# A mixture of experts: the second layer in two bursts of sixteen matmuls per group, with sixteen slots

## The edit

The second layer is issued in the second and the fourth round of a group only, for eight experts at a time: 16 matmuls in a row instead of 8. The tiles `hidden` and `gated` get 16 slots instead of 8, so that eight products can lie there until they are used. The three bias and residual matmuls stay in front of the second layer of expert 0 and move with it.

```diff
-    SLOTS = 8
+    SLOTS = 16
...
                     layers((hid, 2), (gate, 2), (hid, 3), (gate, 3))
-                    for k in range(e, e + QUAD, 2):
-                        second(g, k, p)
+                    if e % (2 * QUAD) == QUAD:
+                        for k in range(e - QUAD, e + QUAD, 2):
+                            second(g, k, p)
```

## What the kernel has to compute

```python
def _L0_ffn_ref(x, gate_w, gate_b, w1, b1, w2, b2, gamma, beta):
    gate_logits = x @ gate_w + gate_b                       # 16 experts
    topk_vals, topk_idx = jax.lax.top_k(gate_logits, K)     # K = 2
    topk_w = jax.nn.softmax(topk_vals, axis=-1)
    h = jax.nn.relu(jnp.einsum('bsh,ehf->bsef', x, w1) + b1)       # 64 -> 128
    expert_out = jnp.einsum('bsef,efh->bseh', h, w2) + b2          # 128 -> 64
    sel = jnp.take_along_axis(expert_out, topk_idx[:, :, :, None], axis=2)
    y = x + jnp.sum(topk_w[..., None] * sel, axis=2)
    # layer norm over y, times gamma, plus beta
...
h = h + _L0_ffn_ref(_layernorm(h, axis=-1), ...)
```

## Baseline

| | before |
|---|---|
| time, median of 3 runs (lowest to highest) | 4809.07 us (4808.55 to 4809.74) |
| profiled execution: its time, its span | 4809.47 us, 4807.7 us |
| busy: TensorE, weight load, VectorE, ScalarE, GpSimd | 95%, 59%, 65%, 45%, 19% |
| stretch 4000 to 4540 us, busy: TensorE, VectorE, ScalarE | 539.92, 427.38, 298.13 us of 540 |
| granted clock of TensorE in that stretch | 1.00 of full speed |

### One profiled run, no edit

How to read it: one execution, slowest core, us unless ns; L and a number is a source line. 1 busy time by engine, 2 the same in 40 slices (tenths; PEclk the granted TensorE clock), 3 DMA queues, 4 the chain that set the end, 5 groups by cost and what they waited for, 6 DMA issues and landing times. The chain is left out here.

```text
span 4807.7 us, 79602 instructions
## 1 busy us (share of the span) xinstructions
PE 4577.8 (95%) x22413; PEld 2814.1 (59%) x22413; DVE 3104.4 (65%) x6733; ACT 2178.8 (45%) x3219; POOL 934.9 (19%) x1501
## 2 busy tenths in 40 slices
PE   3279999999999999999999999997999999999999
PEld 2246666666666666666666666664555555555555
DVE  8855555555555555555555555554878787777776
ACT  1044444444444444444444444444555555555554
POOL 0011111111111111111111110000333333333333
PEclk7679999999999999999999999998999999999999
DMA  3000000000000000000000000001000000000000
GB/s 74 8 3 0 0 1 0 0 0 0 0 0 0 0 0 0 0 0 0 0 0 0 0 0 0 0 0 23 6 7 5 7 5 5 7 5 7 5 5 8
DMA packets 60221, 21.94 MB, mean 5 GB/s; under 512 B 51664, under 2 KB 59984, under 8 KB 59984
## 3 DMA queue, kind: packets, MB, share of 16 engines
q1 hardware_dynamic: 59704, 21.47, 2.1%
q10 hardware_dynamic: 480, 0.00, 0.0%
HBM read 12.82 MB, written 8.65 MB: 4 GB/s over the span
## 5 line engine op out<-in xcount | busy, mean ns | idle before, releaser
L635 ACT ACTIVATE probs<-scores 128x768 f32<-128x768 f32 (+1 forms) x1496 | 1166.0, 792 | 1662.6 <-PE scores L753 1615.4
L884 DVE TENSOR_REDUCE maxima<-tops 128x1 f32<-128x512 f32 x2112 | 1368.5, 687 | 484.4 <-PE tops L712 479.8
L764 PE MATMUL turned<-probs,values 128*64 128x384 f32 x5808 | 1139.2, 499 | 0.0
L751 PE MATMUL scores<-query,keys 100*128 (+1 forms) x2904 | 1011.2, 348 | 0.7 <-issue 0.7
L753 PE MATMUL scores<-query,keys 128*128 (+1 forms) x2904 | 986.1, 340 | 0.0
L712 PE MATMUL tops<-keys,next_q 100*128 100x512 f32 (+1 forms) x2376 | 945.0, 416 | 3.1 <-DVE maxima L884 2.4
L1172 ACT ACTIVATE hidden<-ps_hid,b 128x512 f32<-128x512 f32 x1056 | 703.8, 686 | 536.2 <-PE ps_hid L1227 491.9
L1395 DVE TENSOR_TENSOR gated<-hidden,ps_gate 128x512 f32<-128x512 f32 x1056 | 684.5, 684 | 108.8 <-PE ps_gate L1234 82.4
L712 PEld LDWEIGHTS tops<-keys,next_q 100*128 100x128 f32 x2376 | 442.1, 190 | 370.2 <-DVE maxima L884 265.3
L764 PEld LDWEIGHTS turned<-probs,values 128*64 128x64 f32 x5808 | 358.4, 136 | 471.9 <-issue 390.6
L751 PEld LDWEIGHTS scores<-query,keys 100*128 100x128 f32 x2904 | 551.4, 190 | 129.2 <-issue 73.3
(11 more groups left out here) (145 smaller groups left out, 3298.4 us busy)
## 6 DMA issues: line engine op xcount, KB each, us to landing
out<-result SPq DMA_DIRECT2D x66, 128.0 KB, 2.0
tokens<-in_x SPq DMA_DIRECT2D x8, 256.0 KB, 5.0
w_raw<-in_L_ffn_w SPq DMA_DIRECT2D x2, 512.0 KB, 6.0
pick_raw<-in_pick SPq DMA_DIRECT2D x1, 1024.0 KB, 9.6
waves_q<-in_waves_k SPq DMA_DIRECT2D x1, 594.0 KB
waves_q<-in_waves_q SPq DMA_DIRECT2D x1, 594.0 KB
w<-in_L_ffn_w SPq DMA_DIRECT2D x1, 512.0 KB, 7.9
residual<-in_txt SPq DMA_DIRECT2D x8, 32.0 KB, 2.7
```

The costliest lines, as they stand in the source:

```text
L635: nc.scalar.activation(probs[:, prob_slot(u), 0:k, :], scores[score_slot(u)][:, 0:k, 0:CHUNK], ACT.Exp).then_inc(S["p_done"], 1)
L751: nc.tensor.matmul(scores[score_slot(u)][:, i, 0:CHUNK], keys1[0:E1, cols], query1[0:E1, at], start=True, stop=False)
L764: mm = nc.tensor.matmul(acc[i * CH:(i + 1) * CH, 0:CHUNK], values[:, p, t, :], probs[:, prob_slot(u), i, :], start=(u == 0), stop=(t >= TI ...
L884: ins = nc.vector.tensor_reduce(maxima[:, t, j:j + 1], tops[k % 2][:, :], AX.X, ALU.max)
```

## Measured

New time over old: 1.0043, so close to no change.

The changed kernel takes 4829.73 us (median of 6 runs, 4828.89 to 4831.24) against 4808.94 us before on the same chip (4808.55 to 4809.74): ratio 1.0043, 95% interval 1.003 to 1.0056. It is slower by 20.8 us, and the interval leaves out 1.

A forecast was written before the change was run, and what follows sets the result against it. The prediction took TensorE's issue plus its waits as the bound: per group 0.72 us of new wait less 0.40 us saved gives 0.3 us, in 65 groups about 19 us slower, so 4828 us, range 4800 to 4850.

The forecast's parts named there:

- Step 1: TensorE entering and leaving second-layer bursts: about 0.20 us per burst, two fewer save 0.40 us per group, 26 us in all.
- Step 2: First half of a group: gate 10 waits for VectorE's product of expert 6, which can't move forward, about 0.72 us.
- Step 3: Second half of a group: little new waiting, as the products of experts 12 to 15 keep ahead; no size given.
- The way to the other side: Product of expert 6 comes earlier or later slack absorbs the wait: 26 us kept, about 4783 us; faster by over 0.2%: 0.16.
- TensorE is never idle for long: Experts stage: matmuls stand back to back, about 0.233 us apart, so time is what TensorE issues plus any wait.

The follow-up runs named there:

- the control: Next group's transposes moved in front of the second burst, with four bursts and sixteen slots, against the kernel before: 4791.4 us, ratio 0.9962.

## Looking back

### Why the prediction was right in its time, and wrong in two of its terms

**The main cause.** The change makes TensorE wait more than it saves, and the kernel takes 20.8 us longer. Putting the second layer's bursts together saves about 0.63 us per group: with relu and product cut to a quarter of their columns, so that TensorE hardly had to wait for either, two bursts took 4757.13 us and four took 4797.89 us, 40.8 us apart. But in the full kernel TensorE now runs through the hidden layers and gates of eight experts without the burst that used to give ScalarE and VectorE time to catch up. Against the light kernel with the same bursts the changed kernel loses 4829.7 - 4757.1 = 72.6 us, the kernel before only 4809.6 - 4797.9 = 11.7 us: the full relu and product cost 60.9 us more with two bursts. That 60.9 and 40.8 us leave about the measured 20.8 us follows from the subtraction and proves nothing more. The starts of the matmuls are the check on it: they show 0.81 us of new waits in the first half of a group, up to its first long burst, and 0.15 us in the second, 0.96 x 66 = 63 us.

**Which engine.** VectorE, by its chain in a fixed order from the low half of the next group's tokens (what it takes from them behind TensorE's transposes), over the choice of experts, to the products of experts 6 and 15. Cutting the product alone to a quarter gave 31 us (4798.41 us), cutting the relu alone gave 1.4 us (4828.29 us), both gave 72.6 us. The products are the outer limit, and the relu's waits, some 0.34 us in either half of a group, pay only once the products are out of the way. For those ScalarE is not short of time: it stands idle for 0.36 us in front of relu 6 until hidden layer 6 is there, ends that relu at 4013.97 of the trace, and hidden layer 8 starts at 4014.02. What TensorE waits for is the way to the relu and back over two banks.

**Step 1, what a burst costs: too small.** The prediction took 0.10 us for entering a burst and 0.10 us for leaving it, and held that the matmuls themselves only move: 0.40 us saved per group, as two bursts go. The entering and leaving stand in the timeline as it said (0.33 us for 0.233). But sixteen matmuls in a row take 3.58 us and two times eight take 3.74 us, so each burst has another 0.15 us of its own. By starts that makes 0.70 us per group, by the two kernels with light relu and product 0.62 us.

**Step 2, the wait in the first half: right in kind and nearly in size.** The prediction let gate 10 wait 0.72 us for product 6, which frees its bank and which the prediction took to be fixed against the low half. Product 6 begins 4.98 us after the low half, 4.97 us before the change. The first half lost 0.81 us, as 0.33 us for the relu at hidden layers 8 and 9, which the prediction had not seen, and 0.48 us at gate 10. With the relu alone cut to a quarter the whole 0.80 us stood at gate 10, so the bound is the product's.

**Step 3, "little new waiting" in the second half: wrong.** Its reason, that the products of experts 12 to 15 keep ahead, held: no gate waits there. But it left out ScalarE. The same relu waits cost 0.35 us there, at hidden layers 0 and 1 of the next group, and the kernel before had 0.20 us in that half, at hidden layer 2: 0.15 us net. So the waits were 0.24 us more per group than predicted (0.09 and 0.15), the saving 0.22 to 0.30 us more, and the two errors took each other out: 0.72 - 0.40 = 0.32 us per group forecast, 0.315 measured. The direction was reasoned, and step 2 was nearly right in size, but that the time came within 2 us of the forecast is in part luck.

**The way to the other side.** The prediction let the whole saving stand if product 6 came earlier. Putting the choice of experts behind product 7 did bring it earlier, by 1.68 us, but gave 9 us only (4820.66 us): the same chain then held gate 3 in front of the second burst, which waits for product 15. Here a wait that was moved along an engine working in order came up again at the end of its chain.

**"TensorE is never idle for long" hid a wait.** The prediction took the matmuls to stand back to back. Before the change already, each group's logits waited 0.27 us for the low half. Starting the transposes ahead of the group's last burst took that from both kernels: 4791.4 us with four bursts, 4797.96 us with two. Two bursts stay behind even so, by 6.6 us in place of 20.8 us, as the relu's waits are still there and 0.18 us are left at gate 10. Of the early start's 32 us with two bursts, 18 us are this older wait, as the control shows, and 13 to 14 us belong to the change.

**What the profile's busy share says.** In the stretch from 4000 to 4540 us TensorE is busy for 539.92 us before and 534.91 us after, 99 to 100% both times, while a group is 1.4% longer. The Trainium skill, Perfetto Trace Analysis, section "Identifying the Most-Contended Engine", says that matmul busy time is not a good measure of how close a kernel is to roofline because pipelined instructions look smaller in the trace, and names the weight loads' busy share as one of two things to use instead. The traces agree: with two bursts and light relu and product TensorE is busy for 539.93 us of the same stretch, as much as before, though a group is 3.7% shorter than before (21.433 us for 22.262), while the weight loads rise from 304.41 to 323.12 us. In the changed kernel they fall to 301.00 us, 1.1%, near the 1.4% of the groups.

**Why one late product costs everything behind it.** At gate 10 the next hidden layer, that of expert 11, needs nothing from VectorE, and relu 9, for which it waits, ended at 4016.64; yet it starts only behind the gate (4017.03 and 4017.37). The Trainium skill, TensorE: Matmul & The Clock Gate, section "The mechanism" of the part on packing, says that matmuls start and end strictly in program order and only weight loads are pulled ahead. The trace agrees at this place.

**What stays open.** The saving of two bursts is 0.62 us per group by the kernels with light relu and product and 0.70 us by starts, 0.08 us apart; about 0.05 us of it are two steps of 0.26 us at hidden layers 9 and 1 that the light kernel with two bursts still has. Sixteen slots without the other half of the change were not run against eight with everything else equal. Nothing points to them: with sixteen slots, four bursts and light relu and product, a group is 0.20 us shorter than before, which is the 0.20 us at hidden layer 2, and its bursts take the same 1.87 us.

### What to carry to other kernels

A burst of another kind of matmul is not only cost: while it runs, the engines that feed the next matmuls catch up. Before taking one out, lay the producers' finishing times beside the new start times, for every engine in the loop and to the end of its chain; what is saved on the issuing engine is kept only as far as its producers are ahead. To find which of two late engines holds the loop, lighten each alone and both together: here VectorE's product alone gave 31 us, ScalarE's relu alone 1 us, both 73 us.

### What the runs showed of the hardware that was not expected

In the changed kernel a matmul of 512 columns that had to wait is followed by a step of 0.34 us where 0.233 us is normal (4017.03 to 4017.37 behind a wait of 0.37 us, 4014.02 to 4014.36 behind one of 0.01 us), so that even a very short wait cost some 0.10 us more. A burst of second-layer matmuls, two experts' 64 rows side by side, has about 0.15 us of its own beyond entering and leaving: 1.87 us for 8 records and 3.58 us for 16, so 1.71 us for each 8 and 0.16 us besides. The traces don't show what happens in the array in either case.
